# Two narrow attentions of a four-layer transformer block: work in units of two steps, and PSUM banks dealt out anew

### Which function is being tuned?

```python
# L1 (stage s = 2)
q = _ln((x @ Wq + bq).reshape(b, s1, 16, 16), qn_w, qn_b)
k = _ln((y_main @ Wk + bk) by head); v = y_main @ Wv + bv
ctx     = softmax(q @ k.T * 16**-0.5) @ v            # 112 keys
ctx_dca = softmax(q @ k_dca.T * 16**-0.5) @ v_dca    # 16 keys
x = x + tanh(g[1]) * ((ctx + ctx_dca) @ Wo + bo)
# L3 (stage s = 6)
q = rope((x @ Wq).reshape(b, n, 32, 8), pos); k = rope(ctx @ Wk); v = ctx @ Wv
x = x + tanh(g[3]) * (softmax(q @ k.T / sqrt(8)) @ v @ Wout + bout)
```

### What was edited?

Both narrow attentions now go in units of two steps. The score products take the queries from the transposed tile as it stands, on the 32 (L3) or 64 (L1) rows that hold their four heads, so the spread copies of the queries are gone. Scores have four banks (2 to 5), transposed weights two (6, 7), and their copies four places instead of two. Bank 1 serves query projections (now two batches at a time), query transposes, the transposes of x for the next stages and the output products, one after the other, each behind the waits of `bank_free`. TensorE issues the scores of unit v, the transposes of unit v-2, the values of unit v-3. In L1 the inverse root of the query variances moves from GpSimd (one power per batch) to VectorE (a Newton chain for two batches). In L3 VectorE copies three of four transposed tiles instead of one of two. The residual is added batch by batch. Weights are reordered on the host to the new order of heads. The diff, cut:

```diff
-TURN_LAG, OUT_LAG = 4, 5
+TURN_LAG, OUT_LAG, FINISH_LAG = 2, 3, 4
...
-        order = [(f, g) for f in range(2) for g in range(self.groups)]
-        self.order = order + [("dca", 0)] * (s == 2)
...
+        if s == 2:
+            self.project_at = {6 * a: a + 1 for a in range(3)}
+            self.turn_at = {1: 1, 5: 2, 7: 3, 11: 4, 13: 5, 17: 6, 19: 7}
+            self.x_at = {3: (1, 0), 4: (1, 1), 25: (2, 0), 26: (2, 1)}
+            self.finish_at = {3 * t + (7 if t % 2 else 8): t for t in range(6)} | {24: 6, 27: 7}
+            self.token_at = {1: 0, 2: 1, 3: 2, 4: 3}
+        else:
+            self.project_at = {8 * a: a + 1 for a in range(3)}
+            self.turn_at = {2 + 4 * t: t + 1 for t in range(7)}
+            self.x_at = {4: (1, 0), 5: (1, 1), 28: (2, 0), 29: (2, 1)}
+            self.finish_at = {4 * t + 7: t for t in range(B)}
+            self.token_at = {1: 0, 2: 1}
...
-        return ("scalar", 5 * B + gi // 2 + 1) if gi % 2 else ("vector", gi // 2 + 1)
+        return ("vector", 3 * (gi // 4) + gi % 4) if gi % 4 else ("scalar", 5 * B + gi // 4 + 1)
...
+            pairs = [(f, g) for f in range(2) for g in range(0, self.groups, 2)]
+            for i, (f, g) in enumerate(pairs):
+                yield t, f, [(g, 2 * i, at + 2 * i), (g + 1, 2 * i + 1, at + 2 * i + 1)]
+            if self.s == 2:
+                yield t, "dca", [(0, 4, at + 4)]
...
-            def project(n, t):
-
-                bt = NAR[n // 2].batch_base + t
-                if bt:
-                    pe.wait_ge(n_tok, bt)
...
+            def project(n, a):
+
+                for t in (2 * a, 2 * a + 1):
+                    if t % CB == 0:
+                        pe.wait_ge(xT_cp, 2 * n + 2 + 2 * (t // CB))
+                    for f in range(2):
+                        mm = nc.tensor.matmul(bank[1][:, (t % 2) * D:(t % 2 + 1) * D],
+                                              xT[:, t // CB, f, (t % CB) * P:(t % CB + 1) * P],
+                                              nq[n // 2][:, f, :], start=(f == 0), stop=(f == 1))
+                    mm.then_inc(n_q, 1)
...
+                def bank_free(v):
+
+                    pe.wait_ge(n_qread, na.batch_base // 2 + 1 + sum(at < v for at in na.project_at))
+                    turned = sum(at < v for at in na.turn_at)
+                    pe.wait_ge(n_qT, na.batch_base + 1 + turned)
+                    pe.wait_ge(xT_cp, 2 * n + 2 + sum(at < v for at in na.x_at))
+                    done = [t for at, t in na.finish_at.items() if at < v]
+                    if done:
+                        pe.wait_ge(n_res, na.batch_base // 2 + sum(t % 2 == 0 for t in done))
+                        pe.wait_ge(resid_done, 2 * n + sum(t % 2 for t in done))
...
-                        mm = nc.tensor.transpose(bank[2][:, f * P:(f + 1) * P], q_tok[bt % 2][:, f * P:(f + 1) * P], ident)
+                        cols = slice((t % 2) * D + f * P, (t % 2) * D + (f + 1) * P)
+                        mm = nc.tensor.transpose(bank[1][:, f * P:(f + 1) * P], q_tok[t // 2 % 2][:, cols], ident)
...
-                        mm = nc.tensor.matmul(bank[6 + t // 2 % 2][:, (t % 2) * D:(t % 2 + 1) * D],
-                                              n_out[:, f * P:(f + 1) * P], nout[s][:, f, :],
+                        mm = nc.tensor.matmul(bank[1][:, 0:D], n_out[:, f * P:(f + 1) * P], nout[s][:, f, :],
                                               start=(f == 0), stop=(f == 1))
-                    if t % 2:
-                        mm.then_inc(y_ready, 1)
-
-                steps = list(na.steps())
-                turn(0)
-                project(n, 1)
-                for i in range(len(steps) + OUT_LAG + 1):
-                    if i < len(steps):
-                        t, f, g, k, gi = steps[i]
-                        bt = na.batch_base + t
-                        if gi >= 2:
-                            pe.wait_ge(n_ex, gi - 1)
-                        dst = bank[3 + gi % 2]
+                    mm.then_inc(y_ready if t % 2 else n_y, 1)
...
+                def scores(t, f, steps):
+
+                    bt = na.batch_base + t
+                    pe.wait_ge(n_qT, bt + 1)
+                    for g, k, gi in steps:
+                        if gi >= 4:
+                            pe.wait_ge(n_ex, gi - 3)
+                        dst = bank[2 + gi % 4]
...
-                            pe.wait_ge(n_qx, na.spread_count(t, f))
+
                             pe.wait_ge(n_kbd, na.spread_count(t, f))
-                            w = 4 * na.keys
-                            mm = nc.tensor.matmul(dst[:, 0:w], nqx[s][t % 2][:, f, g, :],
-                                                  kbd[f][t % 2][:, 0:w], start=True, stop=True)
+                            w, rows = 4 * na.keys, slice(4 * na.hd * g, 4 * na.hd * (g + 1))
+                            mm = nc.tensor.matmul(dst[:, 0:w], nqT[bt % 2][rows, f * P:(f + 1) * P],
+                                                  kbd[f][t % 2][rows, 0:w], start=True, stop=True)
                         mm.then_inc(n_s, 1)
...
-                        if gi:
-                            who, count = na.turned_copy(gi - 1)
...
+                        if gi >= 2:
+                            who, count = na.turned_copy(gi - 2)
...
-                            mm = nc.tensor.transpose(bank[5][0:w, u * P:(u + 1) * P],
+                            mm = nc.tensor.transpose(bank[6 + gi % 2][0:w, u * P:(u + 1) * P],
...
+                units = list(na.units())
+                pe.wait_ge(n_qread, na.batch_base // 2 + 1)
+                turn(0)
+                for v in range(len(units) + FINISH_LAG):
+                    if v == 1:
+                        pe.wait_ge(resid_done, 2 * n)
+                    if v < len(units):
+                        scores(*units[v])
+                    if 0 <= v - TURN_LAG < len(units):
+                        turn_weights(*units[v - TURN_LAG])
+                    if 0 <= v - OUT_LAG < len(units):
+                        values(*units[v - OUT_LAG])
+                    if v in na.project_at:
+                        bank_free(v)
+                        project(n, na.project_at[v])
+                    if v in na.turn_at:
+                        bank_free(v)
+                        turn(na.turn_at[v])
+                    if v in na.x_at:
+                        m, f = na.x_at[v]
+                        bank_free(v)
+                        transpose_x(n + m, f)
+                    if v in na.finish_at:
+                        bank_free(v)
+                        finish(na.finish_at[v])
...
-                def spread_q(t, f):
-
-                    pool.wait_ge(n_qT, na.batch_base + t + 1)
-                    if t >= 2:
-                        pool.wait_ge(n_s, na.group_base + (t - 2) * na.n + (f + 1) * na.groups)
-                    shape = [P, na.groups, P]
-                    nc.gpsimd.tensor_tensor(
-                        nqx[s][t % 2][:, f, :, :],
-                        nqT[(na.batch_base + t) % 2][:, f * P:(f + 1) * P].unsqueeze(1).broadcast_to(shape),
-                        group_mask[s].unsqueeze(2).broadcast_to(shape), ALU.mult).then_inc(n_qx, 1)
...
-                def query_rstd(t):
-
-                    pool.wait_ge(n_ss, t + 1)
-                    inverse_root(q_ss[:, 0, :], 1.0 / 16, 1e-6)
-                    nc.gpsimd.tensor_tensor(q_ss[:, 1, :], q_ss[:, 0, :], minus_half.broadcast_to([P, 16]), ALU.pow)\
-                        .then_inc(n_rq, 1)
...
+            def narrow_residual(n, t):
+
+                s, c = n // 2, t // CB
+                base = 4 * (s == 6)
+                if t % 2:
+                    dve.wait_ge(y_ready, 2 * n + t // 2 + 1)
+                else:
+                    dve.wait_ge(n_y, base + t // 2 + 1)
+                dve.wait_ge(n_bias, 2 * (s == 6) + c + 1)
+                x = x_sb[:, t, :]
+                i = stt(x, bank[1][:, 0:D], tg[:, s // 2:s // 2 + 1], x, ALU.mult, ALU.add)
+                if t % 2 == 0:
+                    i.then_inc(n_res, 1)
+                else:
+                    dve.wait_ge(n_res, base + t // 2 + 1)
+                    i.then_inc(resid_done, 1)
+                    dve.wait_ge(resid_done, 2 * n + t // 2 + 1)
...
-                elif s == 2 and part == 3:
-                    dve.wait_ge(n_rq, bt + 1)
-                    tt(v, v, q_ss[:, 1, :].unsqueeze(2).broadcast_to([P, 16, 16]), ALU.mult).then_inc(n_tok, 1)
...
+                elif part == 1:
+                    square_sum(v, q_tmp.rearrange("p (h d) -> p h d", d=16), q_ss[:, 0, :])
+                elif part == 2:
+                    link(ts(x, q_ss[:, 0, :], 1.0 / 16, 1e-6, ALU.mult, ALU.add))
+                    link(ts(t.bitcast(I32), x.bitcast(I32), 1, None, ALU.logical_shift_right))
+                    link(ts(y.bitcast(I32), t.bitcast(I32), -1.0, RSQRT_SEED, ALU.mult, ALU.add))
+                    link(tt(t, y, y, ALU.mult))
```

(164 more changed lines are left out.)

309 lines of the change are left out of this document (82 added, 227 removed).

### Where does the old version spend its time?

The page is one execution under the profiler, slowest core; times in us unless marked ns, Lnnn a source line. Parts: engine busy times, 40 slices in busy tenths (PEclk is TensorE's granted clock), DMA queues, the critical chain, the costliest instruction groups (busy, mean ns, idle before and its releaser), DMA issues.

```text
span 1250.8 us, 18249 instructions
## 1 busy us (share of the span) xinstructions
PE 1093.6 (87%) x5996; PEld 812.5 (65%) x5996; DVE 788.0 (63%) x2111; ACT 613.4 (49%) x1998; POOL 396.1 (32%) x433
## 2 busy tenths in 40 slices
PE   7689996799899999677778998996869999789998
PEld 2467763588788887355567987984535455557775
DVE  5789836885266666546766716718775666586645
ACT  6456542575222211466655615612347778654442
POOL 0311103111232000888723301204057776562000
PEclk9889998999999999699999999998889999999999
DMA  8011100010100000300031000002000000000000
GB/s 298 20 50 35 51 1 1 18 28 1 43 1 1 1 1 10 160 1 2 1 128 80 2 1 1 2 1 98 1 1 2 1 2 1 1 1 1 0 18 17
DMA packets 14012, 33.67 MB, mean 27 GB/s; under 512 B 4064, under 2 KB 7776, under 8 KB 12896
## 3 DMA queue, kind: packets, MB, share of 16 engines
q1 hardware_dynamic: 13920, 32.52, 7.3%
HBM read 31.47 MB, written 1.05 MB: 26 GB/s over the span
## 4 chain that ended last, share of the span: by engine, by line
PE 60%; DVE 23%; ACT 9%; issue 4%; POOL 2%; DMA 1%; DVEq 0%; SPq 0%; ACTq 0%; POOLq 0%
PE bank L498 9%; PE bank L666 7%; PE bank L762 5%; PE bank L889 5%; PE bank L700 4%; PE bank L730 4%; ACT S L1052 2%; PE bank L513 2%; ACT S L1225 2%; PE bank L909 2%; DVE H L1481 2%; DVE S L1481 2%; PE bank L576 2%; DVE neg_max L1693 2%; DVE newton L1488 2%
## 5 line engine op out<-in xcount | busy, mean ns | idle before, releaser
L1299 POOL TENSOR_TENSOR S<-S,row_sum 128x512 f32<-128x512 f32 x64 | 66.6, 1041 | 298.0 <-DVE row_sum L1682 168.1
L1225 ACT ACTIVATE S<-bank,n_max 128x128 f32<-128x128 f32 (+1 forms) x384 | 134.4, 368 | 33.5 <-DVE n_max L2039 31.1
L889 PE MATMUL bank<-H 128*128 128x512 f32 (+1 forms) x192 | 109.6, 658 | 17.8 <-ACT S L1221 7.1
L1417 POOL TENSOR_TENSOR S<-S,n_sum 128x512 f32<-128x512 f32 (+2 forms) x104 | 103.8, 998 | 56.2 <-DVE n_sum L2049 55.7
L2039 DVE TENSOR_REDUCE n_max<-bank 128x4 f32<-128x512 f32 (+1 forms) x96 | 64.1, 667 | 81.6 <-PE bank L889 80.9
L498 PE MATMUL bank<-A,H 128*128 128x256 f32 x512 | 114.0, 380 | 0.0
L498 PEld LDWEIGHTS bank<-A,H 128*128 128x128 f32 x512 | 96.0, 190 | 14.1 <-issue 1.4
L1052 ACT ACTIVATE S<-bank,neg_max,q_rstd 128x128 f32<-128x128 f32 x128 | 56.9, 454 | 77.2 <-DVE neg_max L1488 77.2
L513 PE MATMUL bank<-xT,A 128*128 128x512 f32 x128 | 65.9, 639 | 21.4 <-ACT S L1035 19.5
L1225 ACT ACTIVATION_READ_ACCUMULATOR S<-bank,n_max 128x1 f32 x384 | 80.9, 211 | 0.0
L909 PEld LDWEIGHTS bank<-consts,S 128*128 128x128 f32 (+1 forms) x400 | 50.5, 143 | 46.5 <-issue 40.2
(11 more groups left out here) (287 smaller groups left out, 2802.0 us busy)
## 6 DMA issues: line engine op xcount, KB each, us to landing
Bw<-in_L_wo SPq DMA_DIRECT2D x2, 2048.0 KB, 12.8
Bw<-in_moe_w SPq DMA_DIRECT2D x1, 3072.0 KB, 13.9
A<-in_moe_w SPq DMA_DIRECT2D x1, 2992.0 KB, 10.1
A<-in_L_wq SPq DMA_DIRECT2D x1, 2048.0 KB, 11.7
Bw<-in_L_wqT SPq DMA_DIRECT2D x1, 2048.0 KB, 7.8
x_sb<-in_x SPq DMA_DIRECT2D x2, 512.0 KB, 8.7
A<-in_L_wk SPq DMA_DIRECT2D x1, 1024.0 KB, 7.4
Bw<-in_L_wvT SPq DMA_DIRECT2D x1, 1024.0 KB, 6.6
```

The source lines that it names most:

```text
L889: mm = nc.tensor.matmul(dst[:, 0:w], nqx[s][t % 2][:, f, g, :], kbd[f][t % 2][:, 0:w], start=True, stop=True)
L1225: e = nc.scalar.activation(np_ring[gi % 6][:, cols], bank[3 + gi % 2][:, cols], ACT.Exp, bias=n_max[:, gi % 6, u:u + 1], accum_out=n_sum[: ...
L1299: nc.gpsimd.tensor_tensor(v, v, broadcast(row_sum[:, h, :], [P, CB, P]), ALU.mult)\
L1417: nc.gpsimd.tensor_tensor(v, v, broadcast(n_sum[:, gi % 6, 0:m], [P, m, w]), ALU.mult)\
```

### What were the times without the change?

| what | value |
|---|---|
| time, median of 3 runs (lowest, highest) | 1254.86 us (1252.56, 1255.51) |
| the profiled execution: its time, its span | 1253.42 us, 1250.8 us |
| busy over the span: TensorE, VectorE, ScalarE, GpSimd | 87%, 63%, 49%, 32% |
| steps of L1 in the trace | about 504 to 628 us |
| steps of L3 in the trace | about 928 to 1076 us |

### What happened to the run time?

The kernel now needs 2.9% less time.

The kernel after takes 1217.3 us (median of 4 runs, 1216.3 to 1218.5) against 1254.6 us before: a ratio of 0.9705, 95% interval 0.9689 to 0.9722, or 37.3 us less. The profiled execution's span went from 1250.8 to 1215.5 us.

The account below looks back on a forecast made before the run. It took L3 as bound by TensorE and L1's chain as holding GpSimd's power; 20 us less in L3 and 18 in L1 (14 powers, 8 scores, 4 back) make 38: 1217 us, range 1198 to 1240.

Parts of the forecast that it names:

- Scores side by side, 20 us in L3 and 8 in L1: Score pairs on different row blocks overlap: about 1.3 us for 1.94 in L3 (32 units x 0.64), 16 units x 0.5 in L1.
- L3 is bound by TensorE, and ScalarE is close behind: In L3 TensorE is busy 133 of 148 us, ScalarE 114, so L3 can't go far below 110 us; put at 128.
- a reserve: In L3, stalls on the shared bank, allowed for in putting L3 at 128 us when it can't go far below 110.
- Of 20 us of powers, 14 are won: In L1, GpSimd's powers, 2.9 us per batch ahead of scaling the weights, leave GpSimd: 14 of 20 us won.
- The Newton chain, perhaps 4 us for two batches, off the chain of steps: In L1, VectorE gets a Newton chain in place of GpSimd's powers, perhaps 4 us for two batches, off the steps' chain.
- The shared bank takes about 4 us back in L1: In L1, TensorE must wait in order for the shared bank, which takes about 4 us of the gain back.

### Why was the prediction right, and where its steps were off?

The forecast was 1217 us (1198 to 1240), faster with 0.90; measured were 1217.3 us. The total is right, but that it came out within 0.3 us is luck. Its two halves were off and their errors cancelled: it gave 20 us to L3 and 18 to L1, and the traces show 26.4 less in L3 and 10.0 less in L1, with 2.0 lost between them.

**The main cause of the gain: two score products on different rows of the array run at the same time.** Putting both products of each pair on the same rows, with all other instructions as they are, took the kernel from 1217.3 back to 1249.3 us, so 32.0 of the 37.3 us hang on it. One pair of 512 columns takes 1.13 us on different rows and 1.98 us on the same. By the Trainium skill ("TensorE: Matmul & The Clock Gate", Part 3, "The mechanism") matmuls on different row groups overlap in the array; the trace agrees, with 1.13 us for two where one on all 128 rows took 1.12 before. By the Trainium skill ("TensorE: Matmul & The Clock Gate", "Why this matters for your kernels") a single product with few rows takes as long as one with all; the trace agrees with that too, 1.98 us for two on the same 32 rows against 2 x 0.97 before.

*Scores side by side, 20 us in L3 and 8 in L1.* Right in kind. The forecast drew it from the value products, which already ran side by side on different columns (it counted their eight instructions as eight products; they are four products of two instructions each, and the pieces of its step add up to 1.85 us, where it has 1.84), and took 1.3 us for a pair; the pair costs 1.06 us until the next work starts, so a pair saves 0.85 us against one on the same rows, and not 0.64. In L3 that is 29.6 us less busy time of TensorE, and only 17.1 us of it reach the length of L3: the forecast had the pair too dear and took all of its saving as time, and the two errors nearly cancel. With the pairs of L3 alone on the same rows the kernel took 1239.2 us, 21.9 more; with those of L1 alone 1228.5 us, 11.1 more, where 8 were forecast.

*L3 is bound by TensorE, and ScalarE is close behind.* Right. With only its score pairs on the same rows again, L3 took 17.1 us more. A batch went from 18.1 to 14.9 us on average, 3.7 us for a unit where 3.6 were forecast. The forecast counted L3 as 148 us long, from 928 us on; its first scores come at 918.4 us, and the stretch is 158.3 us. It fell by 26.4 us, 6 more than forecast. The forecast gave nothing to the units, the banks and the longer lead between scores and their use, and with the scores' overlap taken away L3 was still 9.3 us shorter than before: TensorE stood idle for 5.7 us of it in place of 18.0. The shared bank, for which the forecast kept a reserve, costs little there: TensorE waits 3.1 us in all for the residual ahead of projections and of the transposes of x.

*Of 20 us of powers, 14 are won.* About right for the kernel before: without the power it took 1241.1 us, 13.7 less. In the new schedule a power would even cost 18.7 us.

*The Newton chain, perhaps 4 us for two batches, off the chain of steps.* **This is the step that failed.** Leaving the chain out of the kernel after took it from 1217.3 to 1204.5 us, 12.8 less. Its work was sized right (15.9 us of VectorE for four pairs of batches, 4.0 each), but it isn't off the path: in VectorE's order the residual that frees bank 1 stands behind it, and TensorE waits up to 3.5 us for that bank; the reciprocals stand behind it too, and GpSimd waits 51.2 us for them in L1, 35.3 without the chain. With the root back on GpSimd the kernel took 1223.2 us, so the move is worth 5.9 us and not the 14 that were counted, and 3.9 of these lie ahead of L1's first scores.

*The shared bank takes about 4 us back in L1.* Of the right order: TensorE's waits for the residual in front of query transposes are 6.4 us in L1. But most of this is the chain's doing; without the chain they are 1.0 us. The forecast booked the chain and the bank as two things, and they are mostly one.

Put together: 32.0 us for the scores side by side and 5.9 us for the move of the root make 37.9, against 37.3 measured. So all the rest (units, four score banks, lags, the shared bank, no spread copies of the queries) comes to about nothing in sum, if the terms add, but not stretch by stretch. Without the overlap L3 is still 9.3 us shorter than before, and L1 1.1 us longer. With the root's move taken off as well (1.0 us in L1, 3.9 ahead of it), the rest costs about 6 us up to the end of L1, an estimate from these differences: 2 in L1, and 4 ahead of it, where a root for two batches (5.43 us on GpSimd) would stand before the first scores in place of one for a single batch (2.91 us). Which part of the rest helps L3 and which costs L1 was not taken apart. And the units of two with four banks are what lets two score products stand next to each other at all.

TensorE's clock took a little back: the mean granted clock was 0.86 in L1 (0.89 before) and 0.94 in L3 (0.97 before). The difference in L3 lies in its first 26 us, 910.4 to 936.8, where the granted clock was 0.68 and 0.67; before, the first 32 us had 0.87 and 0.80. TensorE stood idle for 6.1 of these 26.4 us, 4.8 of them at a stretch, up to 931.5, until GpSimd had scaled the weights that the next transposes read; but before it was idle for 6.8 us of the first 31.7, so the idle time alone doesn't explain the difference, and its cause stays open. The two levels are 1.2 and 2.4 GHz, so a mean of 0.68 is a mixture of both. In the middle of L3 it was 1.00 in both kernels.

### What carries over to other kernels?

Where a product uses only some of the array's rows, put two such products on different rows next to each other in program order, each with a bank of its own, as this kernel does: the overlap, and not the smaller product, is the gain, and it can be checked by pointing both at the same rows. A chain moved from a slow engine to one with idle time is not free if it stands in order ahead of what frees a shared buffer: take its place in the queue into the sum, not just its length. And what is taken off an engine's busy time isn't all time won: L3 kept 17.1 of 29.6 us. But a busy share of 70% doesn't mean slack either where four engines wait for each other: L1, with TensorE busy for 83 of 116 us, paid 11.1 us for pairs that were 0.75 us longer each.

### What did the runs show of the hardware?

- Small VectorE operations with two inputs in SBUF wait for GpSimd. In the timeline of L1 in the kernel after, the Newton operations on 32 columns take 0.19 us each once GpSimd is between instructions or idle, and 0.65 and about 0.86 us while GpSimd scales; each ends as one of GpSimd's instructions does (583.9, 584.8, 585.7). By the Trainium skill ("SBUF — State Buffer", "SBUF: two separate sides") VectorE with two SBUF inputs and GpSimd share a port pair that one holds for a whole instruction; the trace agrees, and it costs about 1.8 us in that chain. An operation with one tensor input is not safe from it either: the first of the first chain started at 498.34 us and took 1.28 us, ending as GpSimd's fill of a tile did (497.77 plus 1.80), where the same operation took 0.19 us in two later chains.
- GpSimd's power grows with its columns: 2.91 us for 128x16, 5.43 us for 128x32, where a multiply of 128x16 took 0.22 us.
